# A graph and attention layer on one core: the first stage chunk by chunk, one column of sums as two row products, six base chunks ahead of the tail

## The edit

- First stage: the small vectors and W_down are loaded after three chunks of x and the edges after all ten; each chunk's standard deviation is taken on POOL by itself and the chunk normalized right behind the next one's statistics; W_down is scaled by rms_w on ACT in eight instructions where POOL did it in one.
- p0: 64 products with a one-column moving operand become 16 with the column as the stationary operand and 512 columns of Wv moving, as two rows of 512; ACT copies the rows out, and eight turnings on PE (p0c) make the column again.
- Plan: products from 192 us with 7.0 us a group, rounds from 232 us with 8.0 us each; three groups of p are taken before the first round where one was.
- Order: the counting of receivers, the weight pieces and their turnings change places in DVE's and PE's streams.
- EARLY goes from 4 to 6: the base products of chunks 4 and 5 run ahead of the tail.

```diff
-EARLY = 4
+EARLY = 6
...
-PRODUCTS_AT, GROUP_STEP = 200.0, {"p0": 26.0}
-ROUND_0_AT, ROUND_STEP = 212.0, 8.4
+PRODUCTS_AT, GROUP_STEP = 192.0, {"p0c": 2.0}
+ROUND_0_AT, ROUND_STEP = 232.0, 8.0
...
-P0_AT = 10
+P0_AT, P0_TURNED_AT = 8, 11
...
-TURNED_AFTER = {("lin", 0): (2,), ("gram", 1): (3,), ("gram", 2): (4,), ("gram", 3): (5,), ("gram", 5): (6,), ("gram", 7): (7,),
-                ("gram", 8): (8,), ("gram", 13): (9,), ("p", 0): (10,), ("p", 1): (11,)}
+TURNED_AFTER = {("lin", 0): (1,), ("gram", 2): (2,), ("gram", 3): (3,), ("gram", 5): (4,), ("gram", 6): (5,), ("gram", 7): (6,),
+                ("gram", 10): (7,), ("gram", 14): (8,), ("p", 1): (9,), ("p", 2): (10,), ("p", 3): (11,)}
...
             if kind == "p" and i == P0_AT:
-                g.append(("p0", 0, "dve"))
+                g += [("p0", 0, "act"), ("p0", 1, "act")]
+            if kind == "p" and i == P0_TURNED_AT:
+                g.append(("p0c", 0, "dve"))
...
+        p0_row = [mat_b[0:1, 3 - i, HALF:D] for i in range(2)]
...
-            sp.dma_start(dst_i, dst.rearrange("(p t) -> p t", t=TC)).then_inc(edges_in, 16)
...
                 sp.dma_start(xhat[0:n, c, :], x[c * NC:c * NC + n, :]).then_inc(x_in[c], 16)
-            sp.dma_start(wd_sb, w_down.rearrange("(k p) d -> p k d", p=P)).then_inc(gnn_w_in, 16)
...
+                if c == 2:
+                    with nc.allow_non_contiguous_dma(reason="columns of small vectors"):
+                        sp.dma_start(rms_col[:], rms_w.rearrange("(k p) -> p k", p=P)).then_inc(rms_in, 16)
+                    sp.dma_start(wd_sb, w_down.rearrange("(k p) d -> p k d", p=P)).then_inc(wd_in, 16)
+            sp.dma_start(dst_i, dst.rearrange("(p t) -> p t", t=TC)).then_inc(edges_in, 16)
...
-            pool.wait_ge(stats_done, 1)
-            nc.gpsimd.tensor_tensor(rstd[:], small[:], minus_half[:], ALU.pow).then_inc(rstd_done, 1)
-            pool.wait_ge(consts_in, 96)
-            pool.wait_ge(gnn_w_in, 48)
-            nc.gpsimd.tensor_tensor(wd_sb, wd_sb, rms_col[:].unsqueeze(2).to_broadcast([P, KB, HID]),
-                                    ALU.mult).then_inc(wd_scaled, 1)
+            for c in range(C):
+                pool.wait_ge(stats_done, c + 1)
+                nc.gpsimd.tensor_tensor(rstd[:, c:c + 1], small[:, c:c + 1], minus_half[:, 0:1], ALU.pow).then_inc(rstd_done, 1)
...
-                    if n >= 1:
-                        count_receivers(n - 1)
+                    for q in {2: (0,), 3: (1,), 4: (2, 3)}.get(n, ()):
+                        count_receivers(q)
...
-            turn_weights(0, 1)
-
             for c in range(C):
                 if c == 2:
...
-                    turn_weights(1, 2)
+                    turn_weights(0, 1)
...
-                if i == 3:
+                if i == 4:
                     sum_places()
...
                     pe.wait_ge(colsum_done, 1)
-                    group("p0", 0, [(lambda a, j=j: a[:, j:j + 1], view(3 + j // 4)[:, k, (j % 4) * P:(j % 4 + 1) * P],
-                                     colsum[:, k:k + 1], k == 0, k == KB - 1) for j in range(KB) for k in range(KB)])
+                    pe.wait_ge(w_in[0], 48)
+                    for h in range(2):
+                        group("p0", h, [(lambda a: a[0:1, :], colsum[:, k:k + 1], view(3 + h)[:, k, :], k == 0, k == KB - 1)
+                                        for k in range(KB)])
+                if i == P0_TURNED_AT:
+
+                    pe.wait_ge(acc_taken["act"], taken[index_of["p0", 1]])
+                    group("p0c", 0, [(lambda a, j=j: a[:, j:j + 1], p0_row[j // 4][:, j % 4 * P:(j % 4 + 1) * P], ident[0:1, 0:1], True, True)
+                                     for j in range(KB)])
...
-        early = {index_of["p", 0]: 215.0}
+        early = {index_of["p", 0]: 203.0, index_of["p", 1]: 213.0, index_of["p", 2]: 214.0}
...
-            at += GROUP_STEP.get(kind, 7.3)
+            at += GROUP_STEP.get(kind, 7.0)
...
+                elif kind == "p0":
+                    nc.scalar.copy(p0_row[i], a[0:1, :]).then_inc(t, 1)
...
+                        act.wait_ge(rms_in, 16)
+                        act.wait_ge(wd_in, 16)
+                        for k in range(KB):
+                            nc.scalar.activation(wd_sb[:, k, :], wd_sb[:, k, :], ACT.Copy, scale=rms_col[:, k:k + 1]).then_inc(wd_scaled, 1)
...
+            def norm(c):
+                dve.wait_ge(rstd_done, c + 1)
+                nc.vector.tensor_scalar(xhat[:, c, :], xhat[:, c, :], mean_var[:, c, 0:1], rstd[:, c:c + 1],
+                                        ALU.subtract, ALU.mult).then_inc(xhat_done, 1)
+
             for c in range(C):
                 dve.wait_ge(x_in[c], 16)
...
-            nc.vector.tensor_scalar(small[:], mean_var[:, :, 1], LN_EPS, None, ALU.add).then_inc(stats_done, 1)
-            dve.wait_ge(rstd_done, 1)
-            for c in range(C):
-                nc.vector.tensor_scalar(xhat[:, c, :], xhat[:, c, :], mean_var[:, c, 0:1], rstd[:, c:c + 1],
-                                        ALU.subtract, ALU.mult).then_inc(xhat_done, 1)
+                nc.vector.tensor_scalar(small[:, c:c + 1], mean_var[:, c, 1:2], LN_EPS, None, ALU.add).then_inc(stats_done, 1)
+                if c >= 1:
+                    norm(c - 1)
+            norm(C - 1)
...
             one_hots(2)
+            one_hots(3)
             weight_scale(0)
             piece(0)
-            one_hots(3)
-            piece(1)
-            weight_max(1)
             dve.wait_ge(hist_read, PIECES)
...
             nc.vector.tensor_tensor(key, key, key_node, ALU.add).then_inc(csr_done, 1)
-            piece(2)
+            weight_max(1)
+            piece(1)
             dve.wait_ge(csr_in, 64)
...
             nc.vector.tensor_copy(rank_i, rank_f).then_inc(rank_done, 1)
+            piece(2)
             piece(3)
             weight_end(0)
-            weight_scale(1)
-            piece(4)
             dve.wait_ge(perm_in, 16)
...
+            weight_scale(1)
+            piece(4)
             piece(5)
...
             dve.nop().then_inc(colsum_done, 1)
+            take(index_of["p", 0])
             piece(10)
-            take(index_of["p", 0])
+            take(index_of["p", 1])
+            take(index_of["p", 2])
             piece(11)
             weight_end(2)
```

More of the change, by code:

```diff
@@ L215, in gps_layer @@
         x_in = [sem(f"x_in{c}") for c in range(C)]
-        gnn_w_in = sem("gnn_w_in")
+        wd_in, rms_in, wlr_in = sem("wd_in"), sem("rms_in"), sem("wlr_in")
         edges_in = sem("edges_in")
@@ L390, in _ @@
         def _(sp):
-            sp.dma_start(dst_i, dst.rearrange("(p t) -> p t", t=TC)).then_inc(edges_in, 16)
-            with nc.allow_non_contiguous_dma(reason="one value per partition"):
-                sp.dma_start(dst_next[0:EP - 1, :], dst[TC:E].rearrange("(p t) -> p t", t=TC)[:, 0:1]).then_inc(edges_in, 16)
-                sp.dma_start(dst_next[EP - 1:EP, :], dst[E - 1:E].rearrange("(p t) -> p t", t=1)).then_inc(edges_in, 16)
             for c in range(C):
@@ L399, in _ @@
                 sp.dma_start(xhat[0:n, c, :], x[c * NC:c * NC + n, :]).then_inc(x_in[c], 16)
-            sp.dma_start(wd_sb, w_down.rearrange("(k p) d -> p k d", p=P)).then_inc(gnn_w_in, 16)
-            sp.dma_start(wlr_sb[:, :, 0:HID], wl.rearrange("(k p) d -> p k d", p=P)).then_inc(gnn_w_in, 16)
-            sp.dma_start(wlr_sb[:, :, HID:2 * HID], wr.rearrange("(k p) d -> p k d", p=P)).then_inc(gnn_w_in, 16)
+                if c == 2:
[3 more added lines that the diff above has]
+            sp.dma_start(dst_i, dst.rearrange("(p t) -> p t", t=TC)).then_inc(edges_in, 16)
+            with nc.allow_non_contiguous_dma(reason="one value per partition"):
+                sp.dma_start(dst_next[0:EP - 1, :], dst[TC:E].rearrange("(p t) -> p t", t=TC)[:, 0:1]).then_inc(edges_in, 16)
+                sp.dma_start(dst_next[EP - 1:EP, :], dst[E - 1:E].rearrange("(p t) -> p t", t=1)).then_inc(edges_in, 16)
+            sp.dma_start(wlr_sb[:, :, 0:HID], wl.rearrange("(k p) d -> p k d", p=P)).then_inc(wlr_in, 16)
+            sp.dma_start(wlr_sb[:, :, HID:2 * HID], wr.rearrange("(k p) d -> p k d", p=P)).then_inc(wlr_in, 16)
+            sp.dma_start(att_sb[:, :, 0:DH], att.unsqueeze(0).to_broadcast([P, H, DH])).then_inc(consts_in, 16)
             with nc.allow_non_contiguous_dma(reason="columns of small vectors"):
-                for v, to in ((rms_w, rms_col), (bv, bv_col), (bq, bq_col)):
+                for v, to in ((bv, bv_col), (bq, bq_col)):
                     sp.dma_start(to[:], v.rearrange("(k p) -> p k", p=P)).then_inc(consts_in, 16)
-            sp.dma_start(att_sb[:, :, 0:DH], att.unsqueeze(0).to_broadcast([P, H, DH])).then_inc(consts_in, 16)
             sp.dma_start(s_in_bc[:, 0:1], s_in.rearrange("(a b) -> a b", a=1).to_broadcast([P, 1])).then_inc(consts_in, 16)
@@ L426, in _ @@
                         sp.dma_start(unplaced[:, :, 2], csr_dram[1].rearrange("(c p) -> p c", p=NC)).then_inc(csr_in, 16)
```

(38 more changed lines are left out.)

## The computation

```python
def layer(x, src, dst, ...):
    xn = layernorm(x)                                            # 1250 x 1024
    # graph attention: 40000 edges and a self loop per node, 4 heads of 64
    h = (xn * rsqrt(mean(xn^2) + 1e-6) * rms_w) @ W_down         # 1024 -> 256
    xl, xr = h @ Wl, h @ Wr
    msg = xl[src] + xr[dst]
    e = sum_over_64(leaky_relu(msg, 0.2) * att)
    alpha = softmax of e over the edges of one dst
    gnn = (segment_sum(alpha * xl[src], dst)) @ W_up             # 256 -> 1024
    # attention without a softmax, so the products can be taken in another order
    q, k, v = xn @ Wq.T + bq, xn @ Wk.T + bk, xn @ Wv.T + bv
    mix = ((q @ k.T * SCALE) @ v) @ Wo.T + bo
    x = x + gnn + mix
    # feed-forward, inputs and weights rounded to FP4 in blocks of 16
    y = fp4(layernorm(x))
    g, u = y @ fp4(gate_w).T, y @ fp4(up_w).T                    # 1024 -> 512
    return x + fp4(silu(g) * u) @ fp4(down_w).T                  # 512 -> 1024
```

## Where the time went without the edit

| | before |
|---|---|
| median of 3 runs | 1045.91 us (1044.93 to 1047.06) |
| profiled execution: its own time | 1052.3 us |
| profiled execution: span | 1050.6 us |
| PE matmuls busy | 914.9 us (87%) |
| DVE busy | 875.1 us (83%) |
| ACT busy | 552.5 us (53%) |
| GpSimd (POOL) busy | 448.0 us (43%) |
| chain that ended last | PE 30%, ACT 24%, DVE 24%, issue 13% |

### Its profile

One profiled execution on the slowest core, in us unless ns is written; L12 is line 12 of the kernel. 1 busy time (PEld: TensorE's weight loads), 2 busy tenths in 40 slices (PEclk: granted clock), 3 DMA queues, 4 the chain that ended last, 5 costly groups with the idle time before them and its releaser, 6 DMA issues.

```text
span 1050.6 us, 9975 instructions
## 1 busy us (share of the span) xinstructions
PE 914.9 (87%) x2970; PEld 457.1 (44%) x2970; DVE 875.1 (83%) x1021; ACT 552.5 (53%) x1928; POOL 448.0 (43%) x494
## 2 busy tenths in 40 slices
PE   0799979999874799999989999999799899999645
PEld 0576535554364344444434444444344444444222
DVE  6998979865989499999989897899776757777897
ACT  0223313414778377788889896898871511112320
POOL 3310145205777466677777777777710000000000
PEclk9899989999965799999999999999899899999778
DMA  8203443424363435335633553333841000001011
GB/s 268 86 1 116 115 115 78 131 79 156 98 93 98 138 88 171 89 93 173 193 95 96 171 177 92 98 88 101 290 164 57 1 0 1 1 20 41 21 41 75
DMA packets 59460, 105.28 MB, mean 100 GB/s; under 512 B 24631, under 2 KB 32468, under 8 KB 59130
## 3 DMA queue, kind: packets, MB, share of 16 engines
q0 software_dynamic: 18560, 50.70, 18.6%
q1 hardware_dynamic: 40842, 53.92, 15.2%
HBM read 92.30 MB, written 12.45 MB: 100 GB/s over the span
## 4 chain that ended last, share of the span: by engine, by line
PE 30%; ACT 24%; DVE 24%; issue 13%; SPq 2%; DMA 2%; another core or an unknown queue 2%; POOL 1%; DVEq 0%; ACTq 0%; POOLq 0%
ACT round_mem L1056 19%; PE acc L658 15%; PE acc L830 8%; DVE z L1533 4%; DVE turned L1531 4%; ACT pz L1043 3%; DVE acc_sb L1398 3%; PE acc L833 3%; DVE turned L1390 2%; PE acc L863 2%; PE turned L881 1%; POOL perm_dram L550 1%; DVE big_a L1349 1%; DVE round_mem L1155 1%
## 5 line engine op out<-in xcount | busy, mean ns | idle before, releaser
L499 POOL DMA_INDIRECT round_mem<-msg_table,idx x352 | 336.7, 957 | 174.6 <-issue 80.0
L1056 ACT ACTIVATE round_mem<-round_mem,pz 128x65 f32<-128x65 f32 x1408 | 362.7, 398 | 48.7 <-issue 29.1
L658 PE MATMUL acc<-wslot,big_a 128*128 128x512 f32 x512 | 230.2, 609 | 10.2 <-issue 4.6
L658 PEld LDWEIGHTS acc<-wslot,big_a 128*128 128x128 f32 x512 | 99.0, 195 | 138.5 <-issue 130.4
L1398 DVE TENSOR_REDUCE acc_sb<-round_mem 128x260 f32<-128x1820 f32 (+1 forms) x62 | 121.6, 1961 | 40.5 <-ACT round_mem L1056 18.7
L658 PE MATMUL acc<-big_b,wslot 128*128 128x512 f32 x256 | 111.2, 594 | 4.4 <-ACT big_a L994 2.8
L1390 DVE TENSOR_TENSOR turned<-round_mem,turned 128x1560 f32<-128x1560 f32 (+1 forms) x62 | 105.4, 1700 | 5.6 <-DMA round_mem<-msg_table,idx 3.4
L658 PE MATMUL acc<-wslot,big_b 128*128 128x512 f32 x256 | 110.0, 592 | 0.0
L1533 DVE TENSOR_REDUCE z<-turned 128x24 f32<-128x1560 f32 (+1 forms) x62 | 105.1, 1695 | 2.1
L1531 DVE SCALAR_TENSOR_TENSOR turned<-turned,att_sb 128x1536 f32<-128x1536 f32 (+1 forms) x62 | 103.6, 1671 | 0.0
L1043 ACT ACTIVATE pz<-z 128x7 f32<-128x7 f32 (+1 forms) x248 | 56.5, 295 | 68.4 <-DVE z L1538 44.6
(11 more groups left out here) (198 smaller groups left out, 1067.5 us busy)
## 6 DMA issues: line engine op xcount, KB each, us to landing
big_b<-in_x SPq DMA_DIRECT2D x18, 512.0 KB, 18.4
round_mem<-msg_table,idx POOLq DMA_INDIRECT x352
out_x<-big_b SPq DMA_DIRECT2D x9, 512.0 KB
wslot<-in_wv_t SPq DMA_DIRECT2D x2, 2048.0 KB
wslot<-in_wk_t SPq DMA_DIRECT2D x2, 2048.0 KB
wslot<-in_wo_t SPq DMA_DIRECT2D x2, 2048.0 KB
wslot<-in_wq SPq DMA_DIRECT2D x2, 2048.0 KB
wslot<-in_gate_w SPq DMA_DIRECT2D x1, 2048.0 KB
```

The costliest lines, as they stand in the source:

```text
L499: pool.indirect_dma_start(xg[g % 4][:, j, :], None, msg_table, bass.IndirectOffsetOnAxis(idx[:, c, j0 + j:j0 + j + 1], 0)).then_inc(xg_in[ ...
L658: mm = nc.tensor.matmul(o(acc[:, n % 4, :]), a, b, start=first, stop=last)
L1056: ins = nc.scalar.activation(to[:, :, j], xg[g % 4][:, j, h * HR + 1:(h + 1) * HR], ACT.Copy, scale=pz[:, g % 2, j, h:h + 1])
```

## Timing with the edit

The edit saved 3.4% of the run time.

| | before | after |
|---|---|---|
| median, 10 runs each | 1050.31 us | 1013.85 us |
| profiled execution: its own time | 1052.3 us | 1012.78 us |
| profiled execution: span | 1050.6 us | 1010.9 us |
| PE matmuls busy | 914.9 us (87%) | 905.6 us (90%) |
| DVE busy | 875.1 us (83%) | 875.3 us (87%) |

The ratio after to before is 0.9657, 95% interval 0.9621 to 0.9694: some 36 us less. The forecast was 1012 us, 992 to 1031.

What follows compares the result with a forecast made beforehand. TensorE was taken to set the pace from the Gram products through the tail. The sum was -34 (p0) - 11 (first stage) + 29 (base chunks) - 18 (tail) = -34 us: 1012 us predicted, range 992 to 1031.

Steps and rivals of the forecast that it cites:

- p0: One-column products holding TensorE 49.7 us become two row groups with turnings, about 15.5 us: 34 us gained on the path.
- the need for rounds that end some 15 us earlier: VectorE's rounds must end about 15 us earlier for the gain; the stall that goes and an earlier start pay it.
- the terms for the added base products and the tail: Two more base chunks ahead of the tail cost 29 us; the tail gives back about 14 and 4, together 18.
- Its first step: From the Gram products on, TensorE sets the pace, group into group until the base products end at 812 us.
- The first stage: First W_down product, at 36.45 us behind ten norms, can start some 15 us earlier; 11 us counted, an estimate.
- The two base chunks: Base products of two more chunks: 29 us ahead of the tail, 18 us given back in it.
- a second step: Two more base chunks ahead of the tail cost 2 x 58.05/4 = 29 us, counted whole in the sum.
- the strongest way to a slower kernel: Takes planned by 7.0 us groups and 8.0 us rounds leave VectorE and ScalarE waiting; ending near 1055 us; slower 0.05.

## Review

### Why the prediction was right

The forecast, 34 us less, came out at 36 us. The direction was right, and so was the need for rounds that end some 15 us earlier (the last one's scores came 20.0 us earlier); the terms for the added base products and the tail, 29 and 18 us, were near the 26 and 15 measured. Its first step failed: it had TensorE go from group to group without a stop up to the base products' end and so counted TensorE's savings as time saved. The total fits partly by luck.

**The main cause** is that the base products start 50.4 us earlier (703.65 us for 754.06), of which 26 us then go to two more chunks of them and 15 come back in the tail. Between the rounds in which they work on the edges, VectorE (DVE) and ScalarE (ACT) take TensorE's finished groups out of PSUM, each in a round that the plan fixes. The base products start when ACT has taken the last group of t2, the last of the five product steps. The plan's lines in each kernel give the round of this take (they are counted from 0 to 61), the traces the times in us:

| kernel | round of the last t2 take | scores of that round start | take starts | base products start |
|---|---|---|---|---|
| before | 58 | 750.57 | 753.43 | 754.06 |
| before, with the new p0 alone | 57 | 733.66 | 738.61 | 739.25 |
| changed | 54 | 699.56 | 703.01 | 703.65 |
| changed, with the plan's old numbers | 57 | 722.67 | 727.62 | 728.26 |
| changed, with the early first stage undone | 54 | 711.62 | 715.07 | 715.70 |
| changed, with the old p0 | 55 | 712.06 | 715.07 | 718.89 |

In the first five the base products start 0.6 us behind the start of the take. So it was the rounds and the plan that let TensorE go on, and in the kernel before already, where it stood 5.9 us for this take. The change moved the take in two parts: round 58 itself came 15.5 us earlier (735.11 us for 750.57), and the plan takes the group four rounds sooner, another 35.6 us (699.56 for 735.11). TensorE had to have the group ready for that, and had: it reached kv, the third step, 66 us earlier (328.2 us where it was 394.2), and was through with all groups ahead of the base products at 703.3 us, 0.3 us before the take ended.

Each part was needed. With the old p0 put back alone the kernel took 1031.8 us, with the early start of the first stage undone 1026.2 us, with the plan's old numbers 1036.9 us, where the changed kernel took 1013.9: about 18, 13 and 24 us of the 36 (by ratios to the kernel before). They add up to more than the whole, because the later of TensorE and the planned take sets the start, and each of the three runs makes at least one of them late. The new p0 alone in the kernel before gave only 12 us.

**p0.** The forecast took its 49.7 us, as one column of 64 products, down to 15.5 as two rows of 512 turned back, and counted all 34 us as gain. That the new form is shorter held: the two rows took 13.9 us (250.2 to 264.0), the eight turnings 3.4 us, and TensorE stood 3.75 us for the copy of the rows, 21 us in all, 5.5 more than forecast. That the gain lies on the path did not hold. With the old p0 back the end moved by 18 us, not 34: of the missing 16 us, 11 lie in p0 itself, which took 38.7 us there and not 49.6, and 5 in the turnings and the wait that the new form brings. And those 18 us are not TensorE's alone, since the plan with the old p0 takes the last t2 group a round later. With the new p0 alone in the kernel before, kv came 32 us earlier, but the take of the last t2 group, and with it the base products, only 14.8 us earlier; the rest went into waits between kv and the base products (27.5 us where they were 13.0) and longer busy time.

**What the sum left out.** In the changed kernel, too, the stretch from kv to the base products grew, from 359.8 to 375.5 us for the same 50 groups. Its start came 66.0 us earlier and its end, behind the take of the last t2 group, only 50.4; the 15.6 us between them, 10 of waits and 5.5 of longer busy time, were in no term. The rounds did not get slower: their first scores stand (755.0 - 236.9)/61 = 8.49 us apart, and (775.0 - 243.5 - 14.8)/61 = 8.47 before, without the stand of 14.8 us at p0. The plan reckons with 8.0 us a round now; whether that lengthens the stretch is not shown, as with the old 8.4 (and 7.3 us a group) it lasted 376.1 us.

**The first stage.** The forecast gave it 11 us. TensorE's first W_down product came 18.5 us earlier and p, the second of the five steps, 25.1 us earlier; with the early norms and the early scaling of W_down undone the end moved by about 13 us. The term was about right at the end, and too small on TensorE, since a wait of 5.1 us for VectorE's flag on the order of the edges, between the Gram groups, was gone as well. At the base products it was the rounds that carried it: with the early start undone their first scores came 12.3 us later and the take of the last t2 group 12.1 us later, and TensorE stood 7.0 us there.

**The two base chunks.** 29 us more ahead of the tail and 18 us less in it were forecast; measured were 26.1 and 15.4 us. The net, 11 us of loss, is true of the kernel before: EARLY = 6 alone (the base products of six chunks ahead of the tail where there were four) made it 1065 us, 15 us slower. In the changed kernel it is not: with EARLY = 4 put back it took 1017.7 us, not less than with 6. TensorE then stood 15.7 us for the rows of the last round, so the tail began only 15.6 us earlier, and it was 23.0 us longer. About half of the added base products fill time that the rounds would have left idle. This is a second step that failed: the cost was taken as paid in full, where the last round had come to lie close to the base products' end.

**The plan.** The forecast had it as the strongest way to a slower kernel, through takes that come too early and make VectorE wait. The runs show the other side: with the old numbers the takes came too late, TensorE stood 26.6 us before them while it worked on p, the last t2 group was taken in round 57, and 24 us of the gain were gone. The new numbers are no risk beside the gain but a condition of it.

**The offsets.** Up to p the change gave 14 us more than forecast, and in p with p0 about 7 more (41.0 for 34). p0 itself gave 49.6 - 21.0 = 28.5 of these 41.0; some 6 us lie right behind the old p0, where ten of TensorE's instructions took 10.0 us and such ten take 4.5 elsewhere; 2.8 were waits for DVE's takes; the rest was not traced. Against these 21 us more stand the 16 us lost behind kv. Right total, then, by a sum in which the path's parts from p to the base products partly cancel.

**Left open:** what the plan's new numbers alone do in the kernel before, and what the new orders in VectorE's and TensorE's streams do, since neither was run by itself; what released TensorE from 8.9 us of its waits behind kv; and whether EARLY = 6 gains at all here, since the two intervals overlap.

### What to carry to other kernels

Where two chains hand work to each other at planned points, shortening one is worth its length only until the other sets the pace: here 32 us saved on TensorE moved the next stage by 14.8. Before adding up savings, find the hand-over that opens the next stage (here one take in one round) and ask which side reaches it last; look for the stretch that grows, and set the hand-over again with the change. Work moved ahead of a stage costs its full time while its engine is the last to arrive, and less once that engine is early: the same edit was 15 us slower in one kernel and not slower in the other. The product of a matrix with one column was cheaper here with the column held and the matrix streaming, even with the turning back: 21 us where it took 38.7 to 49.6.

### What the runs showed of the hardware

The one-column products ran at a lowered clock. The window of p0 in the kernel before and the 10 us behind it, and the window of p0 in the changed kernel (window; busy us of PE, PEld, DVE, ACT and POOL; granted PE clock, DMA share, GB/s):

```profile
296.35:345.94 49.59, 25.57 (x129) 27.50 (x128) 41.78 (x34) 41.35 (x166) 36.43 (x41) 0.53 0.47 95
345.94:355.98 10.04, 7.88 (x10) 2.68 (x10) 0.00 (x0) 0.00 (x0) 5.78 (x6) 0.50 0.33 94
```

```profile
250.19:264.01 13.82, 13.82 (x33) 2.60 (x33) 13.48 (x10) 11.45 (x47) 10.80 (x13) 1.00 0.58 191
```

TensorE's matmuls were busy for half of the first window, and the granted clock there was 0.53, near the lower of the two levels (1.2 GHz); it was 0.50 in the 10 us behind it, when the next group of p had begun; with the column held it was 1.00 (2.4 GHz). A wait of 7.4 us ahead of 477.03 us in the changed kernel cost more than its length: behind it the granted clock was 0.89, and the first group took 8.56 us where the one ahead of the wait took 7.13.

```profile
477.00:490.00 13.00, 10.61 (x21) 4.64 (x22) 8.80 (x8) 9.28 (x34) 7.36 (x8) 0.89 0.31 73
```

The load of a 128-column block in p0 took 333 ns in the median and 186 at least, and the load of one column takes 84 ns. The Trainium skill, "TensorE: Matmul & The Clock Gate", section "Step-by-step: what each phase is for", says that the time of a weight load scales with the number of columns; in these traces it falls from 186 to 84 ns, far less than 128 to 1.

The pace within p0 is uneven. With the old p0 put back in the changed kernel, the first 44 of its instructions (an f32 product is two) took 5.0 us, the next 14 took 18.8 and the last 70 took 15.1:

```profile
263.95 4.98 PE L660 MATMUL acc<-colsum,wslot 128*128 128x1 f32 x44
...
287.70 15.09 PE L660 MATMUL acc<-colsum,wslot 128*128 128x1 f32 x70 [0.55 <-issue]
```

The whole took 49.6 us in one kernel and 38.7 in another; what makes the difference was not tried.
